# Two banks for the low-rank product, three for x's main product, three places for the turned h, and a reordered feed-forward slot

## The chip, the cores and the metric

The kernel runs on one core of a Trainium2 chip. The metric is the device time of one execution in microseconds (us). The engines of the core run side by side and wait for each other through semaphores: TensorE (PE, matrix products; PEld is its weight load), VectorE (DVE), ScalarE (ACT), GpSimd (POOL) and SyncE (SP, which here only issues transfers, in order). Products land in eight banks of PSUM.

## What is computed

The inputs are 4096 tokens of width 512 (16 sequences of 256). Each sequence picks one of eight low-rank adapters.

```
h      = x @ W.T + ((x @ A[idx].T) @ Bm[idx].T) * scaling[idx]
shared = (silu(h @ Ws_gate) * (h @ Ws_up)) @ Ws_down        # 704 hidden columns
scores = softmax(h @ W_router);  top 2 of 8 experts
routed = sum over the two experts of score * (silu(h @ We_gate[e]) * (h @ We_up[e])) @ We_down[e]   # 352 hidden columns
out    = x + routed + shared
```

Every product keeps its precision by splitting each operand into a high and a low float16 half, and adding high-high, high-low and low-high: three matmuls for each.

## The kernel before, in words

Tokens are worked on in tiles of 128. The program has four stretches.

**The conditional stretch** makes h, one step for each of 32 tiles. The procedures are called `step(c)` on PE, ACT and DVE, and each handles several tiles at different stages. On PE a step is `cond_main(c)` (12 products of 512 columns into one of four banks `p_h`), `cond_delta(c-1)` (the low-rank correction, added to tile c-1's bank), `low_rank(c+1)` (8 small products into the one bank `p_xa`), `transpose_h(c-3)`, `router(c-4)` and `transpose_x(c+2)`. On ACT it is `copy_xt(c+1)`, `high_xa(c)`, `high_h(c-2)`, then at some steps the work on the feed-forward weights, and `copy_hturn(c-3)`, which copies the turned h into one of two places `hturn`. On DVE it is `low_xa(c)`, `low_h(c-2)`, `split_x(c+3)`, then at some steps `low_w` and `scale_w` for the weights. SP issues, in a fixed order, `load_w` (when due), `load_x(c+4)`, `store_h(c-2)` and `store_ht(c-4)` (turned h to memory). Twelve weight pieces fall due in this stretch, two in every five steps: ACT sums a piece in one step (`sum_w`, L663) and splits it in the next (`split_w`, L669), and DVE makes its low half there (`low_w`, L872), after which the landing place is free for the next `load_w`.

Who waits for what: `low_rank(t)` waits for `low_xa(t-1)`, since there is one bank. `copy_hturn(t)` waits until the store of tile t-2 from the same place has landed. `load_x(t)` waits for `split_x(t-2)`.

**The feed-forward** is a row of 135 slots, each one tile times 352 hidden columns: 50 shared slots (25 tiles in two halves of 352), 71 routed slots (each one tile of gathered tokens of one expert), and 14 shared slots for the last 7 tiles. In slot s, PE runs 16 gate and up products with the high half of h (`gate_up_high`, L1366), the six transposes of the previous slot's activations (L1398), the 8 products with the low half (`gate_up_low`, L1373) and the nine down products of the previous slot (L1418). Gate and up alternate and finish together, and one semaphore tells of both. ACT copies the previous slot's transposed activations (`at`, L771), applies silu (L778) and makes the high half (L782). DVE multiplies by up (L1176), finds the largest value and a scale (L800 to L816), makes the low half (L1188), and adds the down product of the previous slot to the sum (L1203). The weights' remaining 18 pieces are prepared beside the first 45 slots.

**The end.** When the routed sums are all added in memory, POOL issues 25 copies of 256 KB from `sum_dram` to `out_dram` (L649), while SP loads the last tiles' operands (`load_ht`, L471; `load_sum`, L493) and stores their results (`store_out`, L502). SP takes these in order: a `load_sum` waits for the `store_out` that frees its buffer, and the following `load_ht` stands behind it.

Of the kernel before, what the change touches and what calls it, by code (L numbers as in the profile page):

```python
# [27 lines left out]
P = 128  # L28
# [11 lines left out]
def adaln_moe_kernel(nc, x, adapter_idx, cond_w, lora_a, lora_b, scalings, w_router,  # L40
# [10 lines left out]
    HR = H - (KH - 1) * P  # L51
    EX = E + 2
# [8 lines left out]
    SLOTS = (ET + 1) * P  # L61
    assert NA <= E and NA % 2 == 0 and ROWS == 96
# [13 lines left out]
    with ExitStack() as ctx:  # L76
# [29 lines left out]
        hturn = sb("hturn", [P, 2, 2, KD, P], F16, actx)  # L106
# [29 lines left out]

        stage_late = wd[:, E - 1, :, :, :].rearrange("p k a d -> p (k a d)").bitcast(F32)
# [17 lines left out]
        act = sb("act", [P, H], F32)  # L155
        a16 = sb("a16", [P, 2, H], F16)
# [42 lines left out]
        p_tx, p_th, p_xa = halves(3, KD), halves(1, KD), ps[0:ROWS, 2, 0:P]  # L199
        p_h = [ps[:, b, :] for b in (4, 5, 6, 7)]  # L200
# [10 lines left out]
        p_g = [ps[:, 2, 0:H], ps[:, 3, 0:H]]  # L211
        p_u = [ps[:, 4, 0:H], ps[:, 5, 0:H]]
# [23 lines left out]
        s_hts = sems("s_hts0", "s_hts1")  # L236
# [17 lines left out]
        s_gu, s_silu, s_a = sems("s_gu", "s_silu", "s_a")  # L254
# [9 lines left out]
        s_out, s_oute = sems("s_out0", "s_out1"), sem("s_oute")  # L264
# [34 lines left out]
        class Slot:  # L299

            def __init__(s, c, i=None):
# [19 lines left out]
                s.hpar = s.hc % 2  # L321

# [8 lines left out]
        def run_slots(eng, do, after=None):  # L331
# [14 lines left out]
            for start, end, per, lead in ((N1, N2, 2, 3), (N2, NS, 4, 5)):  # L346
                for c in range(start, start + lead):
                    straight(c)
                count = (end - start - lead - 1) // per
# [25 lines left out]
        def landed(q):  # L375
            kind = q % 3
            return s_wld[kind], (q // 3 + 1) * (32 if kind == DOWN else 16)

        def w_views(q, half):

            kind, e = chunk(q)
            k, n = (KH, D) if kind == DOWN else (KD, H)
# [7 lines left out]
        def _(sp):  # L390
# [5 lines left out]
            def load_w(q):  # L396
# [6 lines left out]
                if e >= E:  # L403
                    half = e - E
                    src = [ws_gate[:, half * H:(half + 1) * H], ws_up[:, half * H:(half + 1) * H],
                           ws_down[half * H:(half + 1) * H, :]][kind]
                else:
                    src = [we_gate, we_up, we_down][kind][e]
                dst, signal = landing(q), s_wld[kind]
                if kind == DOWN:  # L410
# [3 lines left out]
                    sp.dma_start(dst[0:HR, (KH - 1) * D:KH * D], src[whole:H, :]).then_inc(signal, 16)  # L414
                else:
                    sp.dma_start(dst[:, 0:KD * H].rearrange("p (k h) -> p k h", h=H),
# [6 lines left out]
            def store_ht(t):  # L423
                sp.wait_ge(s_ht, t + 1)
                sp.dma_start(ht_tiles[t], hturn[:, t % 2, :, :, :].rearrange("p a k n -> p (a k n)")
                             ).then_inc(s_hts[t % 2], 16)
# [16 lines left out]
            for c in range(-2, T):  # L443
# [7 lines left out]
                if c == T - 3:  # L451
                    for b in range(2):
                        sp.wait_ge(s_hts[b], 16 * ((T - 6) // 2 - b))
# [88 lines left out]
        def _(pool):  # L542
# [31 lines left out]
            for b in range(2):  # L574
                pool.wait_ge(s_hst[b], 16 * (T // 2))
                pool.wait_ge(s_hts[b], 16 * (T // 2))
# [77 lines left out]
        def _(a):  # L654
            def sum_w(q):

                a.wait_ge(*landed(q))
                if q % 3 == DOWN:
                    a.wait_ge(s_pad, q // 3 + 1)
# [23 lines left out]
            def high_xa(t):  # L683
# [4 lines left out]
                nc.scalar.activation(xa16[0:ROWS, t % 2, :], p_xa, ACT.Copy, scale=fb[0:ROWS, t // TPB:t // TPB + 1]).then_inc(s_xah, 1)  # L688

            def high_h(t):  # L690
# [8 lines left out]
                nc.scalar.activation(h16[:, t % 2, HI, :], p_h[t % 4], ACT.Copy,  # L699
                                     scale=col(hscale, t // 2)).then_inc(s_hhi, 1)  # L700
# [65 lines left out]
            def slot(s, prev):  # L766
# [5 lines left out]
                if s:  # L772
                    a.wait_ge(s_gu, s.n + 1)
# [4 lines left out]
                    nc.scalar.activation(act[:, :], p_g[s.par], ACT.Silu, scale=col(cg, s.n)).then_inc(s_silu, 1)  # L778
# [708 lines left out]
```

## Time and profile before

| | us |
|---|---|
| median of three runs | 1053.21 (1052.26 to 1054.41) |
| the profiled execution: its own time | 1054.1 |
| the profiled execution: its span | 1052.4 |
| PE busy | 994.9 (95%) |
| DVE, ACT, POOL busy | 561.1, 557.6, 310.4 |

The span runs from the first to the last instruction; the execution's own time is 1.7 us longer. PE is by far the busiest engine, so the question at each place is what makes it wait, and how much work it has.

### The profile page before, as it was taken

The page shows a single profiled execution, that of the slowest core. Times are in us where ns is not written, and L with a number is a line of the kernel's source. Part 1 is how long each engine was busy: PE and PEld are TensorE (multiplying, and loading weights), DVE is VectorE, ACT ScalarE, POOL GpSimd, SP SyncE. Part 2 cuts the span into 40 slices and gives each one's busy share as a digit, 9 for nine tenths or more (in the row PEclk, how much of TensorE's full clock was granted, in tenths as well). Part 3 has the DMA queues.
Part 4 walks back from the last instruction along what each step waited for, and adds up shares of the span by engine and source line. Part 5 has one row for each costly group of instructions (what it writes and reads, how often), then busy time and mean ns, then how long its engine had stood idle before and what let it go on. Part 6 is the DMA issues. An engine that isn't in the chain of part 4 may idle for free.

```text
span 1052.4 us, 22506 instructions
## 1 busy us (share of the span) xinstructions
PE 994.9 (95%) x7367; PEld 611.2 (58%) x7368; DVE 561.1 (53%) x1462; ACT 557.6 (53%) x782; POOL 310.4 (29%) x414
## 2 busy tenths in 40 slices
PE   4889888899999999899999999999999999999797
PEld 3555555556555565556666666666666666666454
DVE  6988777377767666456533333333333333334354
ACT  4777777534655654344455555555555555553232
POOL 0000001002777300000244444444444444434200
PEclk8999999999999999999999999999999999999899
DMA  5466666333454641221244444444444444445711
GB/s 156 142 227 222 200 191 224 130 115 117 127 145 119 160 142 60 89 88 54 74 84 80 83 85 81 80 86 84 80 84 85 80 80 87 83 64 127 270 61 40
DMA packets 66965, 120.61 MB, mean 115 GB/s; under 512 B 13600, under 2 KB 23984, under 8 KB 66384
## 3 DMA queue, kind: packets, MB, share of 16 engines
q0 software_dynamic: 19216, 46.31, 22.8%
q1 hardware_dynamic: 47696, 73.58, 22.0%
q8 instruction: 35, 0.57, 0.2%
q14 instruction: 18, 0.15, 0.0%
HBM read 75.80 MB, written 52.71 MB: 122 GB/s over the span
## 4 chain that ended last, share of the span: by engine, by line
PE 68%; DVE 13%; DMA 9%; ACT 7%; issue 2%; SPq 1%; ACTq 0%; POOL 0%; DVEq 0%
PE ps L1366 25%; PE ps L1418 21%; PE ps L1373 13%; PE ps L1398 4%; DMA ht_dram<-hturn 4%; PE ps L1235 3%; DMA wu<-in_x_dram 3%; DVE act L1176 1%; DVE fsm L800 1%; ACT a L782 1%; DMA out_dram<-acc 1%; ACT act L778 1%; DVE wg L842 1%; DVE small L800 1%; DVE h L848 1%
## 5 line engine op out<-in xcount | busy, mean ns | idle before, releaser
L1366 PE MATMUL ps<-wg,ht 128*128 (+1 forms) x1080 | 326.7, 315 | 5.4 <-DMA ht<-ht_dram 5.4
L1366 PE MATMUL ps<-wu,ht 128*128 (+1 forms) x1080 | 326.4, 314 | 0.0
L1418 PE MATMUL ps<-wd,at 128*128 (+3 forms) x1215 | 287.8, 382 | 9.3 <-ACT at L771 9.3
L1176 DVE SCALAR_TENSOR_TENSOR act<-ps,cu,act 128x352 f32<-128x352 f32 x135 | 78.8, 584 | 359.4 <-ACT act L778 359.2
L782 ACT ACTIVATE a<-act,fsm 128x352 f16<-128x352 f32 x135 | 79.3, 588 | 235.6 <-DVE fsm L816 234.0
L1418 PEld LDWEIGHTS ps<-wd,at 128*128 128x128 f16 (+1 forms) x1215 | 117.7, 99 | 140.0 <-ACT at L771 12.3
L771 ACT ACTIVATE at<-ps 128x768 f16<-128x768 f16 x135 | 109.2, 809 | 130.0 <-PE ps L1398 130.0
L1373 PE MATMUL ps<-wg,ht 128*128 (+1 forms) x540 | 163.0, 313 | 0.0
L1373 PE MATMUL ps<-wu,ht 128*128 (+1 forms) x540 | 163.0, 312 | 0.0
L1366 PEld LDWEIGHTS ps<-wg,ht 128*128 128x128 f16 x1080 | 106.1, 98 | 63.2 <-DMA ht<-ht_dram 5.9
L1366 PEld LDWEIGHTS ps<-wu,ht 128*128 128x128 f16 x1080 | 106.2, 98 | 57.0 <-issue 0.3
L628 POOL DMA_INDIRECT sum_dram<-route,idy x71 | 113.4, 1598 | 56.6 <-POOL idy L625 54.8
L778 ACT ACTIVATE act<-ps,cg 128x352 f32<-128x352 f32 x135 | 74.7, 553 | 55.6 <-PE ps L1373 53.6
L1188 DVE SCALAR_TENSOR_TENSOR a<-act,fsm,a 128x352 f16<-128x352 f32 x135 | 78.9, 585 | 46.3 <-ACT a L782 46.3
L1228 PE MATMUL ps<-cw,xt 128*128 128x512 f16 x384 | 94.2, 398 | 6.9 <-DVE cw L940 6.9
L609 POOL COPY idx<-meta 128x1 int32 (+1 forms) x71 | 13.0, 184 | 266.4 <-PE ps L1235 255.1
L592 POOL DMA_INDIRECT meta_dram<-route,pos x64 | 71.3, 1114 | 64.6 <-DVE pos L1118 45.3
L612 POOL DMA_INDIRECT route<-h_dram,idx x71 | 71.0, 1001 | 55.7 <-POOL idx L609 51.3
L800 DVE TENSOR_REDUCE fsm<-act 128x1 f32<-128x352 f32 x135 | 70.2, 520 | 4.7
L674 ACT ACTIVATE ht<-ps 128x1024 f16<-128x1024 f16 x71 | 71.8, 1012 | 0.0
L1398 PE MATMUL ps<-ident,a 128*128 128x128 f16 (+1 forms) x810 | 67.3, 219 | 3.7 <-DVE a L1188 3.6
L1398 PEld LDWEIGHTS ps<-ident,a 128*128 128x128 f16 (+1 forms) x810 | 59.3, 106 | 19.3 <-DVE a L1188 6.1
(208 smaller groups left out, 1052.5 us busy)
## 6 DMA issues: line engine op xcount, KB each, us to landing
wu<-in_x_dram SPq DMA_DIRECT2D x32, 256.0 KB, 4.2
h_dram<-h SPq DMA_DIRECT2D x32, 256.0 KB, 3.8
ht_dram<-hturn SPq DMA_DIRECT2D x32, 256.0 KB, 3.6
ht<-ht_dram SPq DMA_DIRECT2D x32, 256.0 KB, 3.4
acc<-in_x_dram SPq DMA_DIRECT2D x25, 256.0 KB, 2.8
sum_dram<-acc SPq DMA_DIRECT2D x25, 256.0 KB, 2.2
out_dram<-sum_dram POOLq DMA_DIRECT2D x25, 256.0 KB, 8.7
wg<-in_L_ffn_We_gate_dram SPq DMA_DIRECT2D x5, 704.0 KB, 5.7
```

The costliest lines, as they stand in the source:

```text
L628: pool.indirect_dma_start(out=sum_dram, out_offset=bass.IndirectOffsetOnAxis(ap=idy[:, s.par:s.par + 1], axis=0), in_=yout[:, s.par, :], i ...
L771: nc.scalar.activation(at[:, prev.par, :, :, :], p_at, ACT.Copy).then_inc(s_at, 1)
L778: nc.scalar.activation(act[:, :], p_g[s.par], ACT.Silu, scale=col(cg, s.n)).then_inc(s_silu, 1)
L782: nc.scalar.activation(a16[:, HI, :], act[:, :], ACT.Copy, scale=fsm[:, 2:3]).then_inc(s_ahi, 1)
L800: return V.tensor_reduce(o, src, axis, ALU.max, apply_absolute_value=True)
L1176: V.scalar_tensor_tensor(out=act[:, :], in0=p_u[s.par], scalar=col(cu, s.n), in1=act[:, :], op0=ALU.mult, op1=ALU.mult).then_inc(s_a, 1)
L1188: V.scalar_tensor_tensor(out=a16[:, LO, :], in0=act[:, :], scalar=fsm[:, 2:3], in1=a16[:, HI, :], op0=ALU.mult, op1=ALU.subtract).then_inc ...
L1228: mm = pe.matmul(dst, lhs(k, a_), rhs(k, b_), start=(m == 0), stop=(stop and m == len(parts) - 1))
L1366: pe.matmul(dst[s.par], ht[:, s.hpar, HI, k, :], weights(w, s, e, k, wh), start=(k == 0 and wh == HI), stop=False)
L1373: mm = pe.matmul(dst[s.par], ht[:, s.hpar, LO, k, :], weights(w, s, e, k, HI), start=False, stop=(k == KD - 1))
L1398: mm = pe.transpose(p_at[0:m, a_, k, :], a16[:, a_, k * P:k * P + m], ident16[:, :])
L1418: mm = pe.matmul(p_y[prev.par], at[0:rows, prev.par, a_, k, :], weights(wd, prev, e, k, b_)[0:rows], start=(m == 0), stop=(m == len(parts) ...
```

## The change

It has six parts. (1) `p_xa` gets two banks, `p_h` three instead of four, and `hturn` three places instead of two; the thresholds of the waits move with them. (2) The two shared halves are 384 and 320 columns wide instead of 352 and 352. The last block of the narrow half has 64 rows, and they are laid twice into the 128 rows: one product then does what two did, and its down product has eight matmuls instead of nine. For this ACT writes 64 columns of the high half a second time, the weight piece q = 5 gets a special layout (one more transfer and three more DVE operations), and two memsets of spare rows fall away. (3) In each slot the 12 gate products come first, then the transposes, then the 12 up products; gate has its own semaphore, so silu waits for gate alone. (4) Near the end the down product of slot 132 is taken out of slot 133 and put in front of the one of slot 133. (5) Of POOL's 25 copies two are under way at a time. (6) The loop over the last 14 slots is unrolled further.

```diff
-        p_tx, p_th, p_xa = halves(3, KD), halves(1, KD), ps[0:ROWS, 2, 0:P]
-        p_h = [ps[:, b, :] for b in (4, 5, 6, 7)]
+        p_tx, p_th, p_xa = halves(3, KD), halves(1, KD), [ps[0:ROWS, b, 0:P] for b in (2, 7)]
+        p_h = [ps[:, b, :] for b in (4, 5, 6)]
...
             def copy_hturn(t):
                 a.wait_ge(s_th, t + 1)
-                if t >= 2:
-                    a.wait_ge(s_rt, t - 1)
-                    a.wait_ge(s_hts[t % 2], t // 2 * 16)
-                nc.scalar.activation(hturn[:, t % 2, :, :, :], p_th, ACT.Copy).then_inc(s_ht, 1)
+                if t >= 3:
+                    a.wait_ge(s_rt, t - 2)
+                    a.wait_ge(s_hts[t % 3], t // 3 * 16)
+                nc.scalar.activation(hturn[:, t % 3, :, :, :], p_th, ACT.Copy).then_inc(s_ht, 1)
...
             def low_rank(t):
-                if t >= 1:
-                    pe.wait_ge(s_xam, t)
+                if t == 1:
+                    pe.wait_ge(s_lbt, 4)
+                if t >= 2:
+                    pe.wait_ge(s_xam, t - 1)
...
             def cond_main(t):
-                if t >= 4:
-                    pe.wait_ge(s_hlo, t - 3)
+                if t >= 3:
+                    pe.wait_ge(s_hlo, t - 2)
...
             for t in range(S1T):
-                pool.dma_start(out_rows[t], sum_tiles[t]).then_inc(s_oute, 16)
-            pool.wait_ge(s_oute, 16 * S1T)
+                if t >= 2:
+                    pool.wait_ge(s_oute[t % 2], 16 * (t // 2))
+                pool.dma_start(out_rows[t], sum_tiles[t]).then_inc(s_oute[t % 2], 16)
...
+            def product(w, dst, s, e):
+                for k in range(KD):
+                    for a_, wh in ((HI, HI), (HI, LO), (LO, HI)):
+                        mm = pe.matmul(dst[s.par][:, 0:s.width], ht[:, s.hpar, a_, k, :], weights(w, s, e, k, wh),
+                                       start=(k == 0 and a_ == wh), stop=(k == KD - 1 and a_ == LO))
+                return mm
+            def gate(s, e):
...
+                product(wg, p_g, s, e).then_inc(s_gate, 1)
+            def up(s, e):
...
+                product(wu, p_u, s, e).then_inc(s_gu, 1)
+            def down(prev):
...
+                parts = [(k, a_, b_) for k in range(KH) for a_, b_ in ((HI, HI), (HI, LO), (LO, HI))]
+                if prev.width == NARROW:
+                    parts = parts[:-3] + [(KH - 1, HI, HI), (KH - 1, LO, LO)]
...
-                if prev:
-                    e = expert_of(prev)
...
+                if prev and prev.c != NS - 3:
+                    if prev.c == NS - 2:
+                        down(Slot(NS - 3))
+                    down(prev)
```

On PE, in the shared slots, this stood before around the transposes (`wg` and `wu` are the gate and up weights, `wd` the down weights, `a` the activations; x n is a run of n equal ones):

```order
L1366 MATMUL ps<-wu,ht 128x352
L1398 MATMUL ps<-ident,a 128x128 x2
L1398 MATMUL ps<-ident,a 96x128
L1398 MATMUL ps<-ident,a 128x128 x2
L1398 MATMUL ps<-ident,a 96x128
L1373 MATMUL ps<-wg,ht 128x352
L1373 MATMUL ps<-wu,ht 128x352
```

And now, for a wide slot and the narrow one behind it:

```order
L1392 MATMUL ps<-wg,ht 128x384 x12
L1457 MATMUL ps<-ident,a 128x128 x6
L1392 MATMUL ps<-wu,ht 128x384 x12
L1432 MATMUL ps<-wd,at 128x512 x8
L1392 MATMUL ps<-wg,ht 128x320 x12
L1457 MATMUL ps<-ident,a 128x128 x6
L1392 MATMUL ps<-wu,ht 128x320 x12
L1432 MATMUL ps<-wd,at 128x512 x9
```

Between the end of the up products and the next slot's transposes there stood 9 down and 16 gate and up products; now 8 or 9 down and 12 gate products stand there.

At the program's end PE had this before, behind the last slot's gate and up products:

```order
L1373 MATMUL ps<-wu,ht 128x352
L1418 MATMUL ps<-wd,at 128x512 x9
L1398 MATMUL ps<-ident,a 128x128 x2
L1398 MATMUL ps<-ident,a 96x128
L1398 MATMUL ps<-ident,a 128x128 x2
L1398 MATMUL ps<-ident,a 96x128
L1418 MATMUL ps<-wd,at 128x512 x9
```

and now, from the up products of slot 133:

```order
L1392 MATMUL ps<-wu,ht 128x384 x12
L1392 MATMUL ps<-wg,ht 128x320 x12
L1457 MATMUL ps<-ident,a 128x128 x6
L1392 MATMUL ps<-wu,ht 128x320 x12
L1432 MATMUL ps<-wd,at 128x512 x17
L1457 MATMUL ps<-ident,a 128x128 x6
L1432 MATMUL ps<-wd,at 128x512 x8
```

Slot 132's eight down products moved from behind slot 133's up products to behind slot 134's.

## Rows read from the trace of the kernel before

**Rows 1.** Busy time of each engine in three stretches, with clock, DMA share, GB/s:

```profile
26.50:190.00 163.50, 143.66 (x1368) 87.69 (x1365) 129.71 (x274) 119.92 (x160) 8.96 (x21) 0.97 0.61 200
500.00:967.00 467.00, 466.56 (x3436) 290.80 (x3434) 174.65 (x529) 248.80 (x363) 207.84 (x278) 1.00 0.45 81
967.00:1052.40 85.40, 74.22 (x470) 42.88 (x468) 37.03 (x99) 24.26 (x37) 12.13 (x25) 0.94 0.40 136
```

**Rows 2.** Waits, whole span: us in total, times, longest us:

```profile
PE ps L1285 <- DVE wg L824: 17.7, 15, 2.1
PE ps L1418 <- ACT at L771: 9.3, 12, 2.9
PE ps L1366 <- DMA ht<-ht_dram: 5.4, 1, 5.4
...
ACT hturn L708 <- DMA ht_dram<-hturn: 24.0, 14, 3.7
```

**Rows 3.** PE in order of time, starts of four steps' main products (start, duration):

```profile
39.89 2.75 PE L1228 MATMUL ps<-cw,xt 128*128 128x512 f16 x12
...
64.14 2.75 PE L1228 MATMUL ps<-cw,xt 128*128 128x512 f16 x12
...
68.49 2.75 PE L1228 MATMUL ps<-cw,xt 128*128 128x512 f16 x12
...
183.94 2.75 PE L1228 MATMUL ps<-cw,xt 128*128 128x512 f16 x12
```

**Rows 4.** The chain that ended last, 87 to 120 us (start, us, what):

```profile
86.94 0.38 SPq L416
87.37 5.39 DMA wu<-in_x_dram
...
95.22 1.73 DVE wd L872
...
98.50 7.06 DMA ht_dram<-hturn
...
114.21 5.55 DMA wu<-in_x_dram
```

**Rows 5.** DVE in order of time, one step of the conditional stretch:

```profile
96.98 0.34 DVE L824 SCALAR_TENSOR_TENSOR wg<-ps,wu,wg 32x128 f16<-32x128 f32 x1
...
98.02 0.68 DVE L800 TENSOR_REDUCE small<-wu 128x1 f32<-128x512 f32 x1
...
100.88 0.34 DVE L824 SCALAR_TENSOR_TENSOR wg<-ps,wu,wg 32x128 f16<-32x128 f32 x1 [0.43 <-ACT wg L688]
```

**Rows 6.** PE in order of time, one shared slot near the end:

```profile
980.46 2.11 PE L1418 MATMUL ps<-wd,at 128*128 128x512 f16 x9
982.41 0.31 PE L1366 MATMUL ps<-wg,ht 128*128 128x352 f16 x1
...
984.79 0.50 PE L1398 MATMUL ps<-ident,a 128*128 128x128 f16 x6
```

**Rows 7.** The chain that ended last, its last slot:

```profile
1040.64 0.56 ACT act L778
...
1044.11 0.52 PE ps L1398 x6
...
1045.52 3.56 PE ps L1418 x9
```

**Rows 8.** PE in order of time, a down product beside weight work (idle before, releaser):

```profile
320.85 2.12 PE L1418 MATMUL ps<-wd,at 128*128 128x512 f16 x9 [0.43 <-ACT at L771]
```

**Rows 9.** The chain that ended last, 979 to 998 us:

```profile
979.50 10.72 DMA out_dram<-acc
...
993.82 4.23 PE ps L1366 x16
```

**Rows 10.** Landing of L649's first copies; page's row of SP's stores:

```profile
DMA to landing us min/median/max: 3.9/4.4/4.9
...
out_dram<-acc SPq DMA_DIRECT2D x7, 256.0 KB, 2.0
```

More of the change, by code:

```diff
@@ L61, in adaln_moe_kernel @@
     SLOTS = (ET + 1) * P
+    assert 2 * TAIL == P and KD * WIDE == KH * D
     assert NA <= E and NA % 2 == 0 and ROWS == 96
@@ L321, in __init__ @@
                 s.hpar = s.hc % 2
+                s.width = (WIDE, NARROW)[s.half] if shared else H
             def next_routed(s):
@@ L348, in run_slots @@
                     straight(c)
-                count = (end - start - lead - 1) // per
+                count = (end - start - lead - 2) // per
                 loop(start + lead, count, per)
@@ L376, in landed @@
             kind = q % 3
-            return s_wld[kind], (q // 3 + 1) * (32 if kind == DOWN else 16)
+            return s_wld[kind], (q // 3 + 1) * (32 if kind == DOWN else 16) + 16 * (kind == DOWN and q >= 5)
         def w_views(q, half):
             kind, e = chunk(q)
+            if e >= E and kind != DOWN:
+                n = (WIDE, NARROW)[e - E]
+                return (sg, su)[kind][:, :, half, cols[e - E]], landing(q)[:, 0:KD * n].rearrange("p (k n) -> p k n", n=n)
             k, n = (KH, D) if kind == DOWN else (KD, H)
@@ L575, in _ @@
                 pool.wait_ge(s_hst[b], 16 * (T // 2))
-                pool.wait_ge(s_hts[b], 16 * (T // 2))
+            for b in range(3):
+                pool.wait_ge(s_hts[b], 16 * ((T + 2 - b) // 3))
             pool.memset(ones16, 1.0).then_inc(s_z, 1)
@@ L687, in high_xa @@
                     a.wait_ge(s_h, t - 1)
[L688 removed]
+                nc.scalar.activation(xa16[0:ROWS, t % 2, :], p_xa[t % 2], ACT.Copy, scale=fb[0:ROWS, t // TPB:t // TPB + 1]).then_inc(s_xah, 1)
             def high_h(t):
@@ L698, in high_h @@
                     a.wait_ge(s_th, t - 1)
-                nc.scalar.activation(h16[:, t % 2, HI, :], p_h[t % 4], ACT.Copy,
+                nc.scalar.activation(h16[:, t % 2, HI, :], p_h[t % 3], ACT.Copy,
                                      scale=col(hscale, t // 2)).then_inc(s_hhi, 1)
@@ L1170, in beside, with total @@
                     v.wait_ge(s_coef, 15)
+            def total(prev):
+                v.wait_ge(s_dn, prev.n + 1)
+                v.wait_ge(s_cy, prev.n + 1)
+                if prev.c == N2:
+                    v.wait_ge(s_pst[prev.tpar], 16 * (S1T // 2))
+                    V.tensor_scalar(acc[:, prev.tpar, :], p_y[prev.par], col(cy, prev.n), None, ALU.mult
+                                    ).then_inc(s_acc, 1)
+                else:
+                    if prev.half == 0:
+                        loads = prev.tq + 1 - (not prev.first and prev.tpar == S1T % 2)
+                        v.wait_ge(s_xin[prev.tpar], 16 * loads)
+                    else:
+                        v.wait_ge(s_acc, prev.k)
+                    V.scalar_tensor_tensor(out=acc[:, prev.tpar, :], in0=p_y[prev.par], scalar=col(cy, prev.n),
+                                           in1=acc[:, prev.tpar, :], op0=ALU.mult, op1=ALU.add).then_inc(s_acc, 1)
+                if prev.c == N2 + 2:
+                    v.wait_ge(s_xr, 16)
+                    v.wait_ge(s_acc, 2 * (S1T + 1))
+                    V.tensor_tensor(acc[:, S1T % 2, :], acc[:, S1T % 2, :], first_sum[:, :], ALU.add).then_inc(s_accx, 1)
             def slot(s, prev):
@@ L1387, in slot @@
                     if s.c:
-                        gate_up_high(s, e)
+                        gate(s, e)
                     if s.c == 1:
@@ L1396, in slot @@
                         for k in range(KH):
-                            m = P if k < KH - 1 else HR
+                            m = HR if k == KH - 1 and not prev.shared else P
                             mm = pe.transpose(p_at[0:m, a_, k, :], a16[:, a_, k * P:k * P + m], ident16[:, :])
@@ L1453, in _ @@
             pe.wait_ge(s_wfree, 6)
-            gate_up_high(Slot(0), None)
-            gate_up_low(Slot(0), None)
+            gate(Slot(0), None)
+            up(Slot(0), None)
             transpose_h(T - 1)
```

161 lines of the change are left out of this document (79 added, 82 removed).

## The prediction

> **What bounds the kernel now.** I read busy time by stretch first [rows 1]. In the routed slots (500 to 967 us) PE is busy for 466.56 of 467 us at full clock: only fewer or faster products could help. In the conditional stretch it is busy for 143.7 of 163.5 us, DVE for 129.7, ACT for 119.9, with the DMA engines at 0.61: four resources close together, so here buffers and latencies decide. In the last 85 us PE lacks 11 us. The list of waits says where [rows 2]: 17.7 us in 15 waits of `low_rank` (L1285) for `low_xa`, 9.3 us in 12 waits of the down product for ACT's `at`, and one wait of 5.4 us for h from memory. ACT in its turn waited 24.0 us in `copy_hturn` for the store of an earlier turned h.
>
> **The conditional stretch.** PE's steps in order of time [rows 3] run from 39.89 to 183.94: 28 steps in 144.05 us, 5.14 each, 25.7 for five. A step in which nothing is waited for takes 68.49 - 64.14 = 4.35. So PE's own limit is 21.75 for five steps, and 144.05 - 121.8 = 22.2 us is the most that this stretch could give.
>
> What takes the place of the removed waits? The chain that ended last [rows 4] shows two transfers in turn: a load of x (5.39 us) behind DVE's low half of a weight piece, then a store of turned h (7.06). With three places for `hturn`, `copy_hturn` waits for the store of one more step ago, 4.35 us of extra room against a wait of at most a few us: I take that wait as gone. The two banks for `p_xa` let `low_rank(c+1)` go by `low_xa(c-1)`, for which `cond_delta(c-1)` waits anyway. The load of x stays: SP issues `load_x` behind a `load_w` that waits for `low_w`, and DVE's `split_x` two steps on needs it. I take the five steps of this chain: from the end of one `low_w`, SP's issues 0.45 (86.94 to 87.37), x's transfer 5.5 (the two shown took 5.39 and 5.55), `split_x`, `low_w` 1.74 (L872). A DVE step takes 100.88 - 0.43 - 96.98 = 3.47, of which 1.04 lies ahead of `split_x` [rows 5], so `split_x` is 2.4. First half: 0.45 + 5.5 + 2.4 + 1.7 = 10.0. Second half, one step longer since the next weight piece comes three steps on: 0.45 + 5.5 + 2.4 + 0.4 (`scale_w`, an estimate) + 3.5 + 1.7 = 13.9. Together 23.9 for five steps against 25.7 now: 5.6 times 1.9 is **10.5 us**.
>
> The third bank taken from `p_h` counters this: `cond_main(c)` now waits for `low_h(c-3)`, which DVE makes in its step c-1, about 1.1 us after that step begins. In the chain above DVE's step c-1 begins late only behind a weight piece; PE then waits about a us there in place of inside `low_rank`, and catches up while DVE waits for x. I cost it at nothing; its cover is DVE's wait for x. If it is not covered it costs 1 us at each of 12 weight pieces. Below, the stretch may give 4 us (x's transfers at 6.6 us rather than 5.5: 2 times 1.1 times 5.6 = 12 less, or the third bank), above 20 (only PE's limit). Its start and its end (the first `low_rank(2)`, and `copy_hturn` between the last transposes, where the one bank `p_th` stays) I put at **1.5 us** together, between 0 and 3.
>
> **The narrow half.** Nine down products take 982.41 - 980.46 = 1.95 us, 0.217 each [rows 6]. The narrow slots lose one in each of 32 tiles: **6.9 us**. The columns of gate and up are the same in sum: 16 products take 984.79 - 982.41 = 2.38, 0.149 each at 352 columns, so by columns 0.162 and 0.136.
>
> **Gate first.** What covers what in a slot? From silu's start to the transposes the elementwise chain takes 1044.11 - 1040.64 = 3.47 [rows 7], and PE had 1.95 + 2.38 = 4.33 of work over it: nothing waited. Now silu (0.59 with its hand-over) is done beside the up products, and 2.9 + 0.2 for the hand-over remain, plus about 0.15 in a wide slot for four operations on 384 columns, or plus at most 0.3 in a narrow one for the second write of 64 columns (silu of 352 takes 0.56): 3.25 in either. PE covers a wide slot with 8 down and 12 narrow gate products, 1.73 + 1.63 = 3.36, a narrow one with 1.95 + 1.95 = 3.90. So the slack falls from 0.9 to 0.1 in 32 slots, and it still holds. In the routed slots the transposes of the next rows lie there too: nothing is gained or lost in 71 slots.
>
> The waits for `at` (9.3 us) get 4 to 12 products of room more, about 0.5 us. But ACT's weight work stays where it was: where it sums and splits in the same slot, PE waits 0.43 [rows 8]. When the late slot is followed by a narrow one, PE's cover is shorter by 0.4 and the wait grows to about 0.8; when by a wide one, it vanishes. There are nine such places, so 3.9 becomes about 3.2. The longest wait, 2.9 us, is for a late weight load that is issued as before. Sum: **1 us** gained, between -4 and +4. q = 5's extra operations (three on DVE, under 1 us) stand against two memsets that go: nothing.
>
> **The last 14 slots.** `store_out`, a transfer of 2.0 us at other times [rows 10], took 10.72 behind the 25 copies [rows 9]. SP stood at it, so the h of the third tile was issued late, PE waited 5.4 [rows 2], and then its 16 products took 4.23 rather than 2.38, at half clock: 5.4 + 1.85 = 7.2 us. From the store's landing (990.22) to PE's start it was 3.6. With two copies under way the store should take 2 to 4 us, so PE could start at 979.5 + 4 + 3.6 = 987.1, and it wants to at 993.8 - 5.4 = 988.4: **7.2 us**. Are the copies still done in time? The first ones landed in 3.9 to 4.9 us [rows 10], and one issue holds POOL for 12.13 / 25 = 0.49 [rows 1]. A pair takes about 4.9, so 25 take 61 us from 967: over by 1028 on the old clock, when the slots end near 1042. They become the end at 6.0 us for a pair.
>
> **The tail.** Slot 132's down products move behind slot 134's. This does not remove a wait: before, PE idled in front of the last transposes (a chain of 3.47 over 1.95 of products: 1.5 us); now that gap opens in slot 134, with 1.63 of gate products under a chain of 3.25, and closes at the end. But the last down products ran at half clock, 3.56 us for nine against 2.11 [rows 7], behind two gaps close together. Now 3.7 us of products come right before the last transposes, and one gap of about 1 us is left. I take **1.5 us**, 0 if the clock falls all the same. The Trainium skill (TensorE: Matmul & The Clock Gate, "PE-mode transpose") says that transposes do not count as TensorE activity as matmuls do. By that rule the transposes in front of the last products hold nothing, and the sum would be 1.5 less; the trace agrees in so far as the slow products of before also stood right behind transposes.
>
> **Sum:** 10.5 + 1.5 + 6.9 + 1 + 7.2 + 1.5 = 28.6 us. From the profiled execution's own time, 1054.1 (span 1052.4 and 1.7 around it), that is 1025.5. The median of the runs is 0.9 below that execution, so **1024.6 us**.
>
> **Rivals.**
> A (17 in 100): x's load is hidden after all, and the conditional stretch reaches PE's limit: 8 to 10 us more, 1015. For it: DVE waited for x only a few times; against it: it waited for ACT in those same moments, and the chain has x's loads at 5.4 to 5.6 us.
> B (20): the stretch gives only 4 us, since the main product waits for its third bank, or all transfers take longer at a higher rate (DMA share 0.61 already): 1031.
> C (9): in the wide slots the slack of 0.1 us is too small. If the chain is 0.2 us longer than I add up, PE waits 0.1 in 32 slots, and beside weight work ACT and DVE come late: 4 to 6 us less, 1030.
> D (5): pacing doesn't do what it should, since with two copies always under way each store still shares the DMA engines with them: 7.2 us less, 1032. The Trainium skill (DMA: Bandwidth & Descriptors, "Queues, rings and completion order") says that each DMA engine takes turns between queues packet by packet. By that rule alone a store loses the same share to two copies as to 25, which is this rival. The trace disagrees with an even share, 10.72 us against 2.0 being far more than twice.
> E (4), the other side: the gate products one behind another into one bank run slower than gate and up in turn. There are 3240 such products; at 9 ns more for each the gain of 28.6 us is gone, and beyond it the kernel is slower. At 12 ns it ends near 1063. Against it: the nine down products go to one bank one behind another, at 0.217 us for 512 columns, the same 0.42 ns a column as gate and up in turn at 0.149 for 352.
> The forecast itself has 45.
>
> **Numbers.** The forecast alone spans 1019 to 1029. With A, B, C and most of D the range is 1012 to 1034. The measurement can tell 0.2%, some 2 us, from no change. Faster by more than that: all but E and a remainder, 0.94; within it 0.02; slower 0.04.
>
> **What would show it.** Right: no wait of `copy_hturn` for its own store; DVE waiting for x by more than now; steps of about 4.8 us between 40 and 180 us; 12 of PE's waits in the main product; 1183 down products instead of 1215; routed slots at 6.33 us as before; `store_out` under 4 us; no gap of PE near 990. Wrong: waits of the wide slots' transposes for the low half (L1188 before), a slower routed slot, or POOL's copies as the last to end.

## The result and the profile after

| | before | after |
|---|---|---|
| median of the runs, us | 1053.81 (1052.26 to 1058.17) | 1022.43 (1020.87 to 1024.92) |
| profiled execution: own time, span | 1054.1, 1052.4 | 1022.58, 1020.8 |

The ratio is 0.9698 (95% interval 0.9663 to 0.9733): 31.8 us less by the ratio, 31.4 by the medians. The forecast was 1024.6 in 1012 to 1034. The page's own line of busy time:

```profile
PE 975.1 (96%) x7335; PEld 609.9 (60%) x7336; DVE 560.1 (55%) x1463; ACT 551.5 (54%) x814; POOL 332.5 (33%) x414
```

Busy time by stretch, the columns as in [rows 1]:

```profile
26.50:179.00 152.50, 139.32 (x1380) 88.14 (x1378) 130.16 (x276) 121.40 (x161) 9.59 (x21) 0.99 0.65 215
480.00:920.00 440.00, 439.19 (x3275) 278.91 (x3273) 165.52 (x500) 230.70 (x347) 219.23 (x271) 1.00 0.47 82
937.00:1020.80 83.80, 78.15 (x521) 47.06 (x519) 41.40 (x112) 27.59 (x49) 14.32 (x28) 1.00 0.49 145
```

PE now stands still for 13.2 us of the first stretch (19.8 before) and 5.7 of the last 84 (11.2 before). The waits of PE after the change, to be laid beside [rows 2]:

```profile
PE ps L1266 <- DVE h L868: 10.3, 10, 1.9
PE ps L1457 <- DVE a L1241: 7.6, 7, 1.7
PE ps L1432 <- ACT at L789: 6.0, 7, 2.0
...
PE ps L1325 <- ACT xt L699: 0.6, 1, 0.6
```

The 17.7 us of `low_rank` and the wait of 5.4 us for h are gone. Ten waits of the main product for `low_h` have come in their place, and the transposes wait for a longer (3.6 us in 6 waits before). On ACT and DVE:

```profile
ACT hturn L726 <- PE ps L1273: 23.0, 16, 3.9
...
DVE small L820 <- DMA wu<-in_x_dram: 9.0, 9, 1.6
```

`copy_hturn` waits for its transposes and no longer for a store; DVE waits for x (4.1 us in 7 waits before).

To compare kernels, I cut PE's row of time at fixed pieces of work. Main products of the steps, as in [rows 3]; the second row is of a step in the middle, whose products ran at the lower clock level (4.45 us for 2.76):

```profile
39.29 2.76 PE L1266 MATMUL ps<-cw,xt 128*128 128x512 f16 x12 [1.73 <-DVE h L868]
...
96.70 4.45 PE L1266 MATMUL ps<-cw,xt 128*128 128x512 f16 x12 [1.91 <-DVE h L868]
...
172.86 2.75 PE L1266 MATMUL ps<-cw,xt 128*128 128x512 f16 x12
```

The 28 steps took 172.86 - 39.29 = 133.57 us, 144.05 before. The kernel before had slow main products too, two of them (the other starts at 137.19):

```profile
110.22 4.24 PE L1228 MATMUL ps<-cw,xt 128*128 128x512 f16 x12
```

In the slots the cut is the start of the six transposes of each slot's `a`. T0 is the first slot's; T0 to T37 and T38 to T48 are shared slots, T37 to T38 holds the longest wait for `at`, T50 to T118 are routed slots, T119 to T134 the last ones. The stretches of the profiles (each a difference of two starts, the last column from T134 to the span's end, us):

| kernel | steps | T0 | T0-T37 | T37-T38 | T38-T48 | T50-T118 | T119-T134 | T134 to end |
|---|---|---|---|---|---|---|---|---|
| before | 144.05 | 200.76 | 228.20 | 10.65 | 59.33 | 431.62 | 94.48 | 8.29 |
| after | 133.57 | 187.12 | 224.99 | 9.47 | 58.21 | 428.93 | 86.44 | 6.57 |
| after again (e9) | 130.10 | 185.44 | 225.07 | 10.11 | 58.22 | 428.94 | 86.44 | 6.62 |
| two places (e1) | 137.92 | 195.74 | 225.01 | 9.92 | 58.21 | 428.94 | 86.44 | 6.58 |
| one bank (e2) | 135.90 | 190.65 | 225.04 | 8.54 | 58.22 | 428.94 | 86.44 | 6.61 |
| x first (e3) | 124.25 | 179.71 | 225.01 | 9.66 | 58.22 | 428.94 | 86.44 | 6.57 |
| all copies at once (e4) | 131.17 | 184.91 | 225.02 | 10.54 | 58.22 | 428.94 | 94.20 | 6.62 |
| gate and up alternate (e5) | 131.10 | 185.07 | 228.20 | 10.29 | 58.24 | 432.05 | 86.31 | 6.63 |
| equal halves (e6) | 130.74 | 183.98 | 224.38 | 11.37 | 59.33 | 428.94 | 87.50 | 6.79 |
| not late (e7) | 131.05 | 186.34 | 225.06 | 8.26 | 58.22 | 428.94 | 86.10 | 6.62 |

Where the code is the same, the slots repeat within 0.1 us; the steps spread over 130.1 to 133.6, and T37 to T38 over 8.3 to 10.5. In the last slots, the end of the program (as [rows 6, 7]):

```profile
1003.36 2.11 PE L1392 MATMUL ps<-wu,ht 128*128 128x384 f16 x12
1005.31 1.79 PE L1392 MATMUL ps<-wg,ht 128*128 128x320 f16 x12
1008.59 0.51 PE L1457 MATMUL ps<-ident,a 128*128 128x128 f16 x6 [1.48 <-DVE a L1241]
...
1010.57 3.83 PE L1432 MATMUL ps<-wd,at 128*128 128x512 f16 x17
1014.23 0.50 PE L1457 MATMUL ps<-ident,a 128*128 128x128 f16 x6
1015.63 1.90 PE L1432 MATMUL ps<-wd,at 128*128 128x512 f16 x8 [0.90 <-ACT at L789]
```

### The profile page after: what moved, and what is told of

It reads as the page before. It is cut to its first block, busy times and chain, and to the rows that moved or that the text cites. A ratio compares the mean times of both kernels' runs of the same rounds, so it can differ in the third digit from the quotient of the medians.

```text
span 1020.8 us, 22496 instructions
## 1 busy us (share of the span) xinstructions
PE 975.1 (96%) x7335; PEld 609.9 (60%) x7336; DVE 560.1 (55%) x1463; ACT 551.5 (54%) x814; POOL 332.5 (33%) x414
## 4 chain that ended last, share of the span: by engine, by line
PE 51%; DVE 1%; ACT 0%; issue 0%; DVEq 0%
PE ps L1392 29%; PE ps L1432 16%; PE ps L1273 3%; PE ps L1457 3%; DVE act L1229 0%; DVE a L1241 0%; ACT a L802 0%; DVE fsm L820 0%; ACT at L789 0%; DVE acc L1216 0%; DVE fsm L836 0%; DVE fsm L823 0%; DVE cd L1199 0%; DVEq L1227 0%
## 5 line engine op out<-in xcount | busy, mean ns | idle before, releaser
L1432 PE MATMUL ps<-wd,at 128*128 128x512 f16 (+2 forms) x1183 | 277.8, 379 | 6.0 <-ACT at L789 6.0
L1392 PE MATMUL ps<-wg,ht 128*128 (+2 forms) x1620 | 264.9, 313 | 0.0
L1229 DVE SCALAR_TENSOR_TENSOR act<-ps,cu,act 128x352 f32<-128x352 f32 (+2 forms) x135 | 78.8, 583 | 337.8 <-PE ps L1392 325.6
L1392 PE MATMUL ps<-wu,ht 128*128 (+2 forms) x1620 | 263.7, 313 | 0.0
L802 ACT ACTIVATE a<-act,fsm 128x352 f16<-128x352 f32 (+2 forms) x135 | 78.9, 584 | 236.9 <-DVE fsm L836 236.9
L1392 PEld LDWEIGHTS ps<-wg,ht 128*128 128x128 f16 x1620 | 155.9, 98 | 84.7 <-issue 0.6
L1392 PEld LDWEIGHTS ps<-wu,ht 128*128 128x128 f16 x1620 | 152.9, 98 | 69.4
L1241 DVE SCALAR_TENSOR_TENSOR a<-act,fsm,a 128x352 f16<-128x352 f32 (+2 forms) x135 | 78.9, 584 | 55.0 <-ACT a L802 55.0
L796 ACT ACTIVATE act<-ps,cg 128x352 f32<-128x352 f32 (+2 forms) x135 | 73.9, 548 | 2.2 <-DVE cd L1199 2.2
L820 DVE TENSOR_REDUCE fsm<-act 128x1 f32<-128x352 f32 (+2 forms) x135 | 70.2, 520 | 4.7
```

Of the source, the lines that this page charges most:

```text
L796: nc.scalar.activation(act[:, 0:s.width], p_g[s.par][:, 0:s.width], ACT.Silu, scale=col(cg, s.n)).then_inc(s_silu, 1)
L802: nc.scalar.activation(a16[:, HI, 0:s.width], act[:, 0:s.width], ACT.Copy, scale=fsm[:, 2:3]).then_inc(s_ahi, 1)
L1229: V.scalar_tensor_tensor(out=act[:, w_], in0=p_u[s.par][:, w_], scalar=col(cu, s.n), in1=act[:, w_], op0=ALU.mult, op1=ALU.mult).then_inc( ...
L1241: V.scalar_tensor_tensor(out=a16[:, LO, w_], in0=act[:, w_], scalar=fsm[:, 2:3], in1=a16[:, HI, w_], op0=ALU.mult, op1=ALU.subtract).then_ ...
L1392: mm = pe.matmul(dst[s.par][:, 0:s.width], ht[:, s.hpar, a_, k, :], weights(w, s, e, k, wh), start=(k == 0 and a_ == wh), stop=(k == KD - ...
L1432: mm = pe.matmul(p_y[prev.par], at[0:rows, prev.par, a_, k, :], weights(wd, prev, e, k, b_)[0:rows], start=(m == 0), stop=(m == len(parts) ...
```

## The experiments

Times in one table; each line's kernel before ran beside it on the same chip (median 1054.17 for e1 to e4, 1055.55 for e5 to e8, 1054.82 for e9 to e12). The changed kernel ran beside e9 to e12 alone, as e9. Differences of medians below are from its 1022.43; those of e1 to e8 come out within 2 us of the same by the ratios.

| run | median, us | ratio (95% interval) |
|---|---|---|
| e1 | 1032.81 | 0.9799 (0.9770 to 0.9828) |
| e2 | 1026.04 | 0.9738 (0.9708 to 0.9768) |
| e3 | 1014.31 | 0.9613 (0.9587 to 0.9638) |
| e4 | 1029.91 | 0.9765 (0.9733 to 0.9797) |
| e5 | 1029.25 | 0.9757 (0.9740 to 0.9773) |
| e6 | 1024.12 | 0.9696 (0.9670 to 0.9723) |
| e7 | 1020.64 | 0.9671 (0.9655 to 0.9688) |
| e8 | 1010.19 | 0.9565 (0.9549 to 0.9581) |
| e9 | 1021.85 | 0.9691 (0.9675 to 0.9707) |
| e10 | 1036.32 | 0.9829 (0.9813 to 0.9846) |
| e11 | 1021.74 | 0.9690 (0.9674 to 0.9706) |
| e12 | 1008.96 | 0.9562 (0.9546 to 0.9578) |

### The conditional stretch: e1, e2, e10, e3, e9

```diff
-        hturn = sb("hturn", [P, 3, 2, KD, P], F16, actx)
+        hturn = sb("hturn", [P, 2, 2, KD, P], F16, actx)
```

The semaphores of the two places and the thresholds of their waits move with it.

> The changed kernel with hturn back at two places (two banks for the low-rank product and three for the main one stay). Theory: the store of turned h was every second link of the chain in the conditional stretch, so most of its 10.5 us comes back: the 28 steps take 141 to 144 us against 133.6, the kernel ends 8 to 11 us later than the changed one (1022.4), at 1030 to 1033. Rival: the wait that PE's list named, 17.7 us in low_rank for its one bank, was the bound; then two places cost under 3 us.

ACT's wait for its own store is back:

```profile
ACT hturn L726 <- DMA ht_dram<-hturn: 29.4, 14, 3.6
```

10.4 us longer by the medians, but only 4.3 to 7.8 of it lies in the steps; most of the rest lies behind them, up to T0. From the last step's main product to T0 it took 17.86 us, for 14.26 in the changed kernel's first profile and 15.94 in its second. I had put nearly all of it in the steps; that split was wrong.

```diff
-        p_tx, p_th, p_xa = halves(3, KD), halves(1, KD), [ps[0:ROWS, b, 0:P] for b in (2, 7)]
+        p_tx, p_th, p_xa = halves(3, KD), halves(1, KD), [ps[0:ROWS, b, 0:P] for b in (2, 2)]
...
-                if t >= 2:
-                    pe.wait_ge(s_xam, t - 1)
+                if t >= 1:
+                    pe.wait_ge(s_xam, t)
```

> The changed kernel with one bank for the low-rank product (three places for hturn stay). Theory: with the store's wait gone the load of x sets the pace, and PE, waiting in low_rank for low_xa, only lags DVE by a microsecond more; 0 to 3 us later than 1022.4. Rival: the named wait was the bound; 8 us later or more, near 1031.

```profile
PE ps L1325 <- DVE wg L844: 13.5, 14, 2.1
```

Most of the 17.7 us of waits at this line came back [rows 2], but the kernel lost only 3.6 us by the medians (T0 3.5 to 5.2 later). That is at or just beyond the upper end that I gave.

> The changed kernel with two places for the turned h and one bank for p_xa together (p_h stays at three banks). Each of them alone made the time longer, by 10.4 and 3.6 us. Theory: they end different waits of one ring of work, so that each is hidden in part behind the other: together less than their sum, 10.5 to 12.5 us above the changed kernel, and the 28 steps 139 to 142 us. Rival: they add up or more, since before the change the 28 steps took 144; then 14 us or more above, with 143 to 145 us for the steps, and the third bank of p_h costs nothing.

e10 makes both edits. Its steps took 183.75 - 39.78 = 143.97 us, those of before 144.05:

```profile
39.78 2.75 PE L1266 MATMUL ps<-cw,xt 128*128 128x512 f16 x12
...
183.75 2.75 PE L1266 MATMUL ps<-cw,xt 128*128 128x512 f16 x12
```

The rival stands: against e9, from the same chip, 14.5 us are lost, and 10.4 + 3.6 = 14.0. The two parts add up, and beside them taking the fourth bank from `p_h` costs nothing that can be seen. That is shown only where the two old waits are back; no run gives the changed kernel a fourth bank.

```diff
+                if 2 <= c + 4 < T:
+                    load_x(c + 4)
                 for q in due(sum_step, c - 2):
                     if q + 2 < Q1:
                         load_w(q + 2)
-                if 2 <= c + 4 < T:
-                    load_x(c + 4)
```

> The changed kernel with SP issuing load_x ahead of load_w where both are due, so that it no longer stands behind the wait for low_w. Theory (x's load is the link that is left): DVE's waits for x (9.0 us) go, the 28 steps fall from 133.6 towards PE's 121.8, to 124 to 129, and the kernel ends 5 to 9 us earlier, at 1013 to 1017. Rival: the third bank taken from the main product is the bound (PE waits 10.3 us for low_h there); then less than 2 us change.

The steps took 124.25 us where PE's own limit is 121.8; DVE's waits for x are gone, and PE's waits for `low_h` fell to

```profile
PE ps L1266 <- DVE h L868: 3.6, 5, 1.7
```

So x's load, held up on SP behind a weight piece's, was what the steps waited for, and the ten waits for `low_h` were mostly its echo, not the price of three banks: that price is at most what is left here, 124.25 - 121.8 = 2.4 us.

> The changed kernel once more, unaltered, to see how much of its profile is of that one execution. In its first profile the 28 conditional steps took 133.57 us, with one main product at the lower clock level behind a wait at 96.7. Three variants whose code up to the slots is the same took 131.2, 131.1 and 131.1. Theory: the slow product is a matter of one execution and not of piece 5's longer low half; the steps take 130.8 to 131.6 again, and the span is about 1018.5. Rival: it belongs to this kernel's own timing; then 133.4 to 133.8 and 1020.8.

No slow product this time, and 130.10 us for the steps, a little below the range (the row holds eight of the twelve products, at 0.217 us apart):

```profile
96.31 1.90 PE L1266 MATMUL ps<-cw,xt 128*128 128x512 f16 x8 [1.98 <-DVE h L868]
```

The wait of 2.0 us is there again, at full clock. So the changed kernel's first profile was some 3 us slower here than its second by chance. e6, without piece 5's extra operations, waits less at this place (0.73 us) and still needs 130.74: they cost nothing that can be told from the spread, as forecast.

### The slots: e5, e6, e11

```diff
-                product(wg, p_g, s, e).then_inc(s_gate, 1)
+                    pe.wait_ge(s_a, s.n - 1)
+                for k in range(KD):
+                    for wh in (HI, LO):
+                        for w, dst in ((wg, p_g), (wu, p_u)):
+                            pe.matmul(dst[s.par][:, 0:s.width], ht[:, s.hpar, HI, k, :], weights(w, s, e, k, wh),
+                                      start=(k == 0 and wh == HI), stop=False)
```

> The changed kernel with its order gate first undone: gate and up products alternate on their two banks, and silu waits for the last of both. Two questions. The routed stretch (first to last transposes ahead of a turned a) took 442.4 us in the changed kernel and 445.2 before. Theory: gate first is what shortened it, since the rest of the slot's chain (silu, product, split, transposes, copy to at) starts earlier and the gap of 0.05 us ahead of a down product goes; then this kernel shows 445 again, and PE waits for at about 9 us in 12 places. Rival: the 2.8 us come from something else (where the registers are loaded); then it shows 442 to 443. In the shared slots the theory expects 0 to 2 us. In all 3 to 5 us above the changed kernel's time, 1025.5 to 1027.5; by the rival 0 to 2, under 1024.5.

T50 to T118 is 432.05, before 431.62: against e5, gate first gives 3.1 us in the routed slots and 3.1 more in T0 to T37. The reason is behind the transposes, in the copy `at`. Rows of PE and ACT in a routed slot of the kernel before, and PE's in the next one:

```profile
702.59 0.50 PE L1398 MATMUL ps<-ident,a 128*128 128x128 f16 x6
703.13 0.81 ACT L771 ACTIVATE at<-ps 128x768 f16<-128x768 f16 x1 [0.66 <-PE ps L1398]
...
703.97 0.31 PE L1373 MATMUL ps<-wu,ht 128*128 x1
704.17 2.12 PE L1418 MATMUL ps<-wd,at 128*128 x9
...
710.33 0.31 PE L1373 MATMUL ps<-wu,ht 128*128 x1
710.48 2.11 PE L1418 MATMUL ps<-wd,at 128*128 x9
```

And after:

```profile
701.16 0.50 PE L1457 MATMUL ps<-ident,a 128*128 128x128 f16 x6
701.50 1.95 PE L1392 MATMUL ps<-wu,ht 128*128 x12
701.70 0.81 ACT L789 ACTIVATE at<-ps 128x768 f16<-128x768 f16 x1 [0.63 <-PE ps L1457]
703.29 1.46 PE L1432 MATMUL ps<-wd,at 128*128 x6
```

From the start of the transposes the copy ends at 1.35 us in both (703.13 + 0.81 - 702.59). The down product followed at 1.58 before, 0.23 behind the copy; now 12 products lie between, not 8, and it starts at 2.13.

A bare hand-over is shorter: in the slots where a wait for `at` is listed, the down product starts 0.05 us behind the copy's end. In a routed slot the weights' place depends on the expert, and PE's sequencer works it out in registers. The trace has it held at the wait for `at` (L1412) until 703.97; only then come the register instructions, the load of the weights at 704.16 and the product at 704.17. So the product came 704.17 - 703.97 = 0.20 us behind the one before it, where products of this width otherwise follow at 0.149. In the next slot it came in time (710.48 - 710.33 = 0.15).

These two kinds of slot alternate: before they took 6.365 and 6.330 us on average (431.62 / 68 = 6.35), now every one takes 6.307. The 0.05 us in every second slot is 1.7 of the 2.7 us between before and after. More than half of the rest stands behind the last down product of the other slots (0.232 us to the next product for 0.215), and why is not shown. Nothing of this is long enough to be listed as a wait.

In the shared slots with weight work the listed waits show the same:

```profile
275.33 2.12 PE L1432 MATMUL ps<-wd,at 128*128 128x512 f16 x9 [1.09 <-ACT at L789]
```

in e5, and in the changed kernel

```profile
277.89 2.12 PE L1432 MATMUL ps<-wd,at 128*128 128x512 f16 x9 [0.54 <-ACT at L789]
```

```diff
-    WIDE = KH * P
-    NARROW = 2 * H - WIDE
-    TAIL = NARROW - (KH - 1) * P
+    WIDE = H
```

With it go the doubled rows, the eight-product down part and the special layout of piece 5.

> The changed kernel with the shared experts' widths equal again: both halves 352 wide, nine down products in every shared slot, no doubled rows, and the usual low half for the shared down pieces. Theory: 16 slots of the narrow half lose what 24 products at 320 instead of 352 columns and one of nine down products gave, 6.9 us by the forecast, but the step at 96.7 us no longer waits for the longer low half of piece 5 (1.9 us wait and a main product at the lower clock level, 4.45 for 2.76 us), which gives 1 to 3.5 back. Net 3.5 to 6 us above the changed kernel, 1026 to 1028.5, with the main product at 96.7 at 2.8 us. Rival: the extra instructions of piece 5 cost nothing at the end of the stretch, since x's transfer is what it waits for; then 28 steps take 133.6 again and the whole is 6.9 above, 1029.3.

Neither theory: equal halves cost about nothing in the median. T38 to T48 lost 1.11 us and T119 to T134 1.06, about 0.22 a pair of slots as costed; but T0 to T37, 18 pairs, got 0.69 us shorter where 4 us of loss were due. The changed kernel shows why, in DVE's and PE's rows behind slot 6:

```profile
228.94 0.23 DVE L1060 COPY route<-route 128x128 f32<-128x128 f32 x1
229.08 0.28 DVE L1061 TENSOR_TENSOR route<-route 128x128 f32<-128x128 f32 x1
229.40 0.55 DVE L1229 SCALAR_TENSOR_TENSOR act<-ps,cu,act 128x320 f32<-128x320 f32 x1
229.46 2.11 PE L1392 MATMUL ps<-wg,ht 128*128 128x384 f16 x12
...
232.39 0.51 PE L1457 MATMUL ps<-ident,a 128*128 128x128 f16 x6 [0.81 <-DVE a L1241]
```

The up products had ended at 227.5, but DVE still did routing work, so its chain began 1.9 us late. With equal halves the same wait is

```profile
228.36 0.51 PE L1435 MATMUL ps<-ident,a 128*128 128x128 f16 x6 [0.20 <-DVE a L1221]
```

Where DVE or ACT sets the pace, less work on PE is turned into waiting: in T0 to T37 the changed kernel's listed waits sum to 7.8 us (4.7 for `a`, 3.1 for `at`), e6's to 3.6 (2.4 and 1.2).

```diff
                 if c == 6:
+                    route_second_mid()
+                if c == 7:
+                    route_second_rest()
+                if c == 8:
                     route_counts()
-                if c == 7:
+                if c == 9:
+                    route_payload()
```

The other pieces of the routing work are cut and moved in the same way, up to slot 28.

> The changed kernel with DVE's routing work, which stands beside slots 1 to 11 in pieces of 5 to 13 operations, cut into pieces of 3 to 7 beside slots 1 to 28 (PE's two products of it move from slot 6 to 8, ACT's exp from 1 to 2). Theory: in the first 18 pairs of slots the narrow half's 0.22 us a pair were lost because DVE comes late to the up product behind this work, and PE waits for a (1.34, 0.86, 0.81, 1.66 us) and for at (0.98). With shorter pieces these waits go, except that of the first slot: 3.5 to 5 us less between the transposes of slot 1 and slot 37, and 1017.5 to 1019 for 1022.4. Rival: the work is only moved, beside slots in which DVE and ACT also prepare weights, and PE waits there: 0 to 2 us less.

T0 to T37 took 220.82 us, 4.2 less, as the theory had it. Yet the time did not move: the steps took 132.38 and T0 came 2.6 us later than in e9, with two products at the lower clock level (the code up to there is the same, and why it came later is not shown), and T37 to T38 took 11.23:

```profile
415.33 3.31 PE L1484 MATMUL ps<-wd,at 128*128 128x512 f16 x8 [4.00 <-ACT at L789]
```

That wait is for a weight piece on its way from memory. It does not simply grow as a kernel gets there earlier: e3 got there at 404.7 us and took 9.66, e1 at 420.7 and took 9.92. The two that took longest, e11 (11.23) and e6 (11.37), are those in which SP issued the load latest, 1.7 and 1.0 us before T37; in most others it was 3.0. The issue stands behind the store of a sum.

### The end: e4, e7

```diff
-                if t >= 2:
-                    pool.wait_ge(s_oute[t % 2], 16 * (t // 2))
```

> The changed kernel with POOL's 25 copies issued without a wait, as before. Theory: store_out takes about 10 us again, PE idles 4 to 6 us near the third of the last tiles and runs at half clock behind it; 6 to 8 us later, 1029 to 1030. Rival: the shorter slots and the other orders had made room; under 2 us.

The store is slow again, and the chain that ended last runs through it as in [rows 9]:

```profile
956.52 9.90 DMA out_dram<-acc
966.45 0.32 SPq L507
966.81 4.27 DMA ht<-ht_dram
971.13 4.02 PE ps L1390 x12
```

In the changed kernel SP stood at the same store from 957.63 to 959.87, and at the next from 963.22 to 967.25:

```profile
957.63 0.34 SPq L516 DMA_DIRECT2D out_dram<-acc  x1
959.87 0.32 SPq L507 DMA_DIRECT2D acc<-sum_dram  x1
960.24 0.43 SPq L485 DMA_DIRECT2D ht<-ht_dram  x1
963.22 0.34 SPq L516 DMA_DIRECT2D out_dram<-acc  x1
967.25 0.32 SPq L507 DMA_DIRECT2D acc<-sum_dram  x1
```

Pacing gives 94.20 - 86.44 = 7.8 us. It also thins out the traffic: with two copies under way the DMA engines are busy for 0.70 of the time (958 to 996 us), where before it was 1.00 (978 to 990). No run tells the shorter queue from the free time on the DMA engines.

```diff
-                if prev and prev.c != NS - 3:
-                    if prev.c == NS - 2:
-                        down(Slot(NS - 3))
+                if prev:
                     down(prev)
```

> The changed kernel with the down product of the third slot from the end in its usual place again instead of behind the next slot's. Theory, as forecast: without it PE stands twice in the last slots with nothing to do (for a and for at), and the last down product runs at the lower clock level as before (3.2 to 3.6 us for 1.90): 1.5 to 2.5 us longer, 1024 to 1025, all of it behind 1000 us. Rival: the cold product comes from elsewhere, and this order gives nothing: the last product stays at 1.90 and the time is within 0.5 us.

Neither the theory nor a plain nothing: the last slots are 0.34 us shorter without the late product, and the last down product still runs at full clock:

```profile
1008.72 2.10 PE L1430 MATMUL ps<-wd,at 128*128 128x512 f16 x9
1011.98 0.51 PE L1455 MATMUL ps<-ident,a 128*128 128x128 f16 x6 [1.16 <-DVE a L1241]
1013.40 1.90 PE L1430 MATMUL ps<-wd,at 128*128 128x512 f16 x8 [0.90 <-ACT at L789]
```

The late product only trades a wait for `a` of 1.16 us at the end for one of 1.48 a slot earlier.

### Better versions: e8, e12

```diff
                 load_due(2 * t)
+                if 2 * t + 1 == sum_slot[QN - 2] - 2:
+                    load_due(2 * t + 1)
                 store_sum(Slot(2 * t + 1))
```

> Two edits on the changed kernel: SP issues the load of x ahead of that of a weight piece in the conditional steps (which alone took 8.1 us off), and the load of one shared weight piece in the routed slots is issued ahead of the store of a sum, behind which it waited; the changed kernel's PE waited 1.96 us for at near 416 us, behind DVE's split of that piece. Theory: the piece lands earlier, this wait and the slow products behind it go: 2 to 3 us less in the routed stretch (first to last transposes 439.5 to 440.5 instead of 442.4), and the whole is 1011 to 1012.5. Rival: the wait only moves to another piece or slot, since the work of DVE and ACT around it is the same: the stretch stays at 442 and the whole at 1014.

I named the place wrongly (the piece lies in the shared slots ahead of the routed ones), but the wait is gone: T37 to T38 took 5.65 us for 9.5 to 10.1, with no wait listed there. In e8, 12.2 us are gained over the changed kernel by the medians.

> Four edits on the changed kernel together: x's load ahead of the weight piece's, weight piece 28 issued ahead of the store of a sum, the routing work spread, and the late down product undone. Theory: each acts at its own place, so they add up: 12.2 us (the first two, measured together) and 3.5 to 5 (routing) and 0.3 (the last slots took 86.1 for 86.4 us without the late product), 1004 to 1007. Rival: the routing work gives 0 to 2, and then 1008 to 1010.

T0 to T37 is 220.80 again, but 1.9 us came back in T38 to T48, where ACT now waited for the next weight piece:

```profile
430.67 1.48 ACT L684 ACTIVATE wd<-stage 128x1536 f16<-128x1536 f32 x1 [2.28 <-DMA stage<-in_L_ffn_We_down_dram]
...
433.00 2.12 PE L1485 MATMUL ps<-wd,at 128*128 128x512 f16 x9 [1.69 <-ACT at L792]
```

The ratios of e8 and e12 are the same within their intervals. Both beat the changed kernel, by some 1.3%.

## Where the prediction was right, and where it was not

The total was missed by 2.2 us. The terms, with what the runs put in their place (gate first is e5 against e9 and the narrow half e6 against e9, both over T0 to T37, T38 to T48, T50 to T118 and T119 to T134; pacing is e4 against after in T119 to T134; the rest is before against after, the tail being 8.29 - 6.57 less the 0.34 us that the late product costs):

| term | predicted | measured |
|---|---|---|
| steps, their start and end | 10.5 + 1.5 | 13.6 (e9: 15.3), T0 |
| narrow half | 6.9 | 1.5 |
| gate first and waits for `at` | 1 | 6.1 |
| last slots: pacing | 7.2 | 7.8 |
| tail | 1.5 | 1.4 |
| T37 to T38, said to stay | 0 | 1.2 |

The right column sums to 31.6, the difference of the spans. By stretch it fits less well: T0 to T37 became 3.2 us shorter, where the two terms give 3.1 - 0.7 = 2.4, and T50 to T118 2.7, where e5 gives 3.1.

**The steps: right in mechanism.** The wait for the store went, the one bank's waits went, and x's load behind the weight piece set the pace: 133.57 / 5.6 = 23.9 us for five steps, the number forecast, and 23.2 in e9. The two links fit too: from one `low_w` of DVE to the next it took 9.1 to 10.9 and 13.4 to 14.4 us in turn, forecast 10.0 and 13.9. That the number was met exactly is luck: 133.57 is the slowest of six profiles with this code, by a slow main product of some 1.7 us, and the two slow ones of before (3 us) were not in the sum. That the third bank costs nothing held beside the old waits (e10), and in e3 it costs at most 2.4 us. Rival A and rival B both fell, but e3 shows that A was a change of two lines away.

**The narrow half: the step "nine down products take 1.95, the narrow slots lose one in each of 32 tiles" failed** in the first 18 or so of the 32. It priced a product of PE without asking who sets the pace in the slots where DVE does routing and ACT and DVE prepare weights. It was right in the rest (0.22 us a pair). That the routing work is what hides it is argued from the rows and from e11, where T0 to T37 gave up 4.2 us; no run has equal halves and spread routing together.

**Gate first: "in the routed slots nothing is gained or lost" failed.** I compared the cover of the chain from silu to the transposes and left out the second chain, transposes to `at` to down product, 1.58 us under 0.34 + 1.19 of work. That one, with the register work behind the wait, was past its limit in every second slot; the four products more took it off PE's path. Moving the same four products ahead of it was costed at 0.5 us per listed wait, which e5 confirms (1.09 and 0.54), but not in the slots that list none. Of the nine waits beside weight work four were left, at 0.52 to 0.54 us, where 0.8 or nothing was forecast. The errors in these two terms nearly cancel (7.6 for 7.9). That is luck, and it is why the total came out so close.

**Pacing: right**, in place, mechanism and size. Rival D does not hold. By the rule of taking turns (the Trainium skill, DMA: Bandwidth & Descriptors, "Queues, rings and completion order") the store would have kept its share whether two or 25 copies are queued; the trace disagrees, with 9.90 us in e4 against 2.2 and 4.0. How much of this is the length of the queue stays open, since the DMA engines also had free time (0.70 busy).

**The tail: the size was right, not its cause.** From T134 to the end it went from 8.29 to 6.57 us, 0.2 of it one product less, and the rest the clock. But e7 has the full clock without the late product, so "3.7 us of products right before the last transposes" is not what kept it, and the late product itself costs 0.3 us. What did is open: the gaps ahead are 1.16 and 0.90 us in e7, and were 1.56 and 0.90 before [rows 7]. That transposes do not hold the clock (the Trainium skill, TensorE: Matmul & The Clock Gate, "PE-mode transpose") would have let the clock fall in either order; in none of the changed kernels did it, so the rule decided nothing here.

**The other rivals.** C: the list of waits has the wide slots' `a` only beside routing work and at the very end, so 0.1 us of slack was enough. E: twelve gate products of 352 columns start at 699.37 and the transposes behind them at 701.16, so 0.149 us each, the same as alternating.

**T37 to T38: said to stay, and it gave 1.2 us.** Profiles with the same slots took 8.3 to 10.5 us there, so this is no gain of the change that the runs can show.

What stays open: why the steps differ by up to 3.5 us between executions of the same code, and why the last weight pieces land later in e12.

## What to carry to other kernels

When a loop's order is changed, list every chain that PE covers, with its length and its cover, not only the one that waits; a chain at its limit costs hundredths of a us in each turn and is in no list of waits. Compare the period of the turns instead, and look at what the sequencer still has to do behind its wait. A saving on the busiest engine counts only in the turns that it leads: count those beside other engines' work apart. And look at what stands ahead of a load in the issuing queue: two moved lines (e3) gave 8 us, as much as the paced copies.

## What was not expected of the hardware

With 25 copies from memory to memory in the queue, a store of 256 KB took 9.90 us (10.72 before); with two, 2.0 to 4.0. The copies themselves landed in 2.8 to 5.2 us, median 3.5, two at a time:

```profile
out_dram<-sum_dram POOLq DMA_DIRECT2D x25, 256.0 KB, 3.5
```

And a wait of 1.6 to 2.0 us at the same place left the following main product at the lower clock level in two of six profiles (the changed kernel's first, behind 1.91 us, and e11, behind 1.98; 4.45 us for 2.76), and at full clock in e4, e5, e7 and e9, there behind 1.98, whose code up to there is the same.
